# Column sums of h from row sums of x and of the corrections, added up by GpSimd

## What was changed

The sums of h over all rows are no longer read off the corrected groups. They are computed as (sum of all rows of x) times the weights, plus the sum of all corrections. ScalarE, while it copies `raw` to `x_hi`, also sums along the rows (`accum_out`); x stands transposed there, so these are the sums of the columns of x. GpSimd adds each turn's `zz` to `z_sum`, between two scatters. After the last correction VectorE reduces the sums of x, and TensorE does 12 products with the weights and 2 with ones for `z_sum`, all into `pd[0]`. ScalarE's squares wait for the read-back itself instead of VectorE's addition; the loads into buffers 3 to 6 of the second half wait for the finished column sums instead of the last correction.

```diff
+        x_sums = s1("x_sums", [P, KC, G + 1], F32)
+        x_sum = s1("x_sum", [P, KC], F32)
...
+        z_sum = sr("z_sum", [P, 2, D], F32)
...
@@ sync
-                sp.wait_ge(s_z, 2 * U)
+                sp.wait_ge(s_b0, 1)
                 load2(EARLY2, KEPT)
@@ tensor
+                pe.wait_ge(s_ev, TG * G + 1)
+                pe.wait_ge(s_fold, 1)
+                for kc in range(KC):
+                    hi, lo = dT_hi[0][:, kc, :], dT_lo[0][:, kc, :]
+                    pe.matmul(pd[0][:], hi, wc["hi"][:, kc, :], start=kc == 0, stop=False)
+                    pe.matmul(pd[0][:], hi, wc["lo"][:, kc, :], start=False, stop=False)
+                    pe.matmul(pd[0][:], lo, wc["hi"][:, kc, :], start=False, stop=False)
+                pe.wait_ge(s_zt, U)
+                pe.matmul(pd[0][:], ones_ff[:], z_sum[:, 0, :], start=False, stop=False)
+                pe.matmul(pd[0][:], ones_ff[:], z_sum[:, 1, :], start=False, stop=True).then_inc(s_b0, 1)
                 pe.wait_ge(s_a2, G - 2)
...
-                pe.wait_ge(s_fold, 3)
-                pe.matmul(pd[0][:], ones_ff[:], acc1[:, 0, :], start=True, stop=True).then_inc(s_b0, 1)
...
-                pe.wait_ge(s_fold, 5)
+                pe.wait_ge(s_fold, 3)
@@ scalar
-                act.activation(x_hi[:, b, kc, 0:n], raw[:, b, kc, 0:n], ACT.Copy).then_inc(s_xh, 1)
+                act.activation(x_hi[:, b, kc, 0:n], raw[:, b, kc, 0:n], ACT.Copy,
+                               accum_out=x_sums[:, kc, g:g + 1] if isinstance(g, int) else None).then_inc(s_xh, 1)
...
                 if u > 1:
                     act.wait_ge(s_sc[h][u % 2], 16 * (u // 2))
+                    act.wait_ge(s_zt, u - 1)
...
             def square(g, t):
                 n = rows_in(g)
                 if t == 0:
-                    act.wait_ge(s_a1, g + 1)
+                    act.wait_ge(read_back(g), stored(g) if g < G - 2 else 16)
@@ vector
-            def take_sums(g):
-                n, t = rows_in(g), tiles_in(g)
-                dve.wait_ge(read_back(g), stored(g) if g < G - 2 else 16)
-                dve.wait_ge(s_clear, 1)
-                if g > 0:
-                    dve.wait_ge(s_a1, g)
-                dve.tensor_tensor(acc1[0:n, 0:t], acc1[0:n, 0:t], sums_of(g)[0:n, 0:t], ALU.add).then_inc(s_a1, 1)
+            def sum_x():
+                dve.wait_ge(s_xh, KC * G + KC)
+                link(dve.tensor_reduce(x_sum[:], x_sums[:], AX.X, ALU.add))
+                dve.wait_ge(s_z, 2 * U - 1)
+                whole = x_sum[:].unsqueeze(2).to_broadcast([P, KC, P])
+                link(dve.tensor_copy(dT_hi[0][:], whole))
+                dve.tensor_tensor(dT_lo[0][:], whole, dT_hi[0][:].bitcast(F32), ALU.subtract).then_inc(s_fold, 1)
...
-                    if u == U + 1:
-                        take_squares(sums_at(u - 1))
-                    if sums_at(u) is not None:
-                        take_sums(sums_at(u))
                     if u == U:
+                        sum_x()
+                    if U <= u <= U + 1:
                         take_squares(sums_at(u - 1))
...
-                dve.wait_ge(s_a1, G + 1)
-                dve.tensor_tensor(acc1[:, 0:2], acc1[:, 0:2], acc1[:, 2:4], ALU.add).then_inc(s_fold, 1)
-                dve.wait_ge(s_fold, 1)
-                dve.tensor_tensor(acc1[:, 0], acc1[:, 0], acc1[:, 1], ALU.add).then_inc(s_fold, 1)
-                dve.wait_ge(s_fold, 2)
-                dve.tensor_tensor(acc1[:, 0], acc1[:, 0], acc1[:, 4], ALU.add).then_inc(s_fold, 1)
@@ gpsimd
+                def take_z(u):
+                    pool.wait_ge(s_ze, 2 * u + 2)
+                    if u > 0:
+                        pool.wait_ge(s_zt, u)
+                    pool.tensor_tensor(z_sum[:], z_sum[:], zz[:, u % 2], ALU.add).then_inc(s_zt, 1)
+
                 for u in turns():
                     p = pair_at(u)
                     if pair_at(u + 1) is not None:
                         gather(u + 1, 0)
                         gather(u + 1, 1)
                     if pair_at(u - 1) is not None:
                         add_z(u - 1, 1)
+                        take_z(u - 1)
                     if p is not None:
                         add_z(p, 0)
```

More of the change, by code:

```diff
@@ L178, in bass_sage_batchnorm_residual_layernorm_kernel @@
         sr = allocator(right, "right")
-        acc1 = sr("acc1", [P, TG, D], F32)
         acc2 = sr("acc2", [P, TG, D], F32)
@@ L201, in bass_sage_batchnorm_residual_layernorm_kernel @@
         e_count = sg("e_count", [P, 1], F32)
+        acc1 = sg("acc1", [P, TG, D], F32)
         general.close()
@@ L276, in bass_sage_batchnorm_residual_layernorm_kernel @@
         s_sl_end = [sem(f"h_end_loaded{i}") for i in range(3)]
-        s_a1, s_sq, s_a2 = sem("sums_taken"), sem("squares_ready"), sem("squares_taken")
+        s_zt, s_sq, s_a2 = sem("z_taken"), sem("squares_ready"), sem("squares_taken")
         s_fz, s_fzd = sem("dump_cleared"), sem("dump_set")
@@ L1207, in take_squares @@
                 dve.wait_ge(s_sq, TG * g + t)
+                dve.wait_ge(s_clear, 1)
                 if g > 0:
@@ L1327, in _ @@
                 dve.tensor_tensor(squares[:, 0:2], squares[:, 0:2], squares[:, 2:4], ALU.add).then_inc(s_fold, 1)
-                dve.wait_ge(s_fold, 4)
+                dve.wait_ge(s_fold, 2)
                 dve.tensor_tensor(squares[:, 0], squares[:, 0], squares[:, 1], ALU.add).then_inc(s_fold, 1)
@@ L1440, in _ @@
             left = pool.value_load(left_over[0:1, 0:1], min_val=0, max_val=1)
-            pool.memset(acc1[:], 0.0)
+            pool.memset(z_sum[:], 0.0)
             pool.memset(acc2[:], 0.0).then_inc(s_clear, 1)
@@ L1450, in _ @@
             with pool.If(left > 0):
+                pool.memset(acc1[:], 0.0)
                 number(iota_0[:], [[1, P]], 0, 0)
```

## The program it belongs to

```python
summed = jax.ops.segment_sum(x[src], dst, num_segments=n)     # x: 50000 x 512, float32
cnt = jax.ops.segment_sum(jnp.ones((src.shape[0],), x.dtype), dst, num_segments=n)
aggr = summed / jnp.maximum(cnt, 1.0)[:, None]
h = aggr @ W_l.T + b_l + x @ W_r.T
mu = jnp.mean(h, axis=0)
var = jnp.mean(jnp.square(h - mu), axis=0)
h_norm = (h - mu) * jax.lax.rsqrt(var + EPS) * gamma + beta
x = _layernorm(x + jax.nn.relu(h_norm), axis=-1)
```

## The kernel as it stood

| | before |
|---|---|
| median of 3 runs | 2496.44 us (2495.31 to 2500.17) |
| profiled execution, its time | 2497.32 us |
| profiled execution, its span | 2495.6 us |
| busy TensorE / VectorE / ScalarE / GpSimd | 1736.5 / 1958.4 / 1471.0 / 1405.5 us |
| granted TensorE clock, mean | 0.852 |
| HBM traffic | 512.70 MB read, 246.22 MB written |

### One profiled run, no edit

One profiled execution on the slowest core, in us unless ns is written; L12 is line 12 of the kernel. 1 busy time (PEld: TensorE's weight loads), 2 busy tenths in 40 slices (PEclk: granted clock), 3 DMA queues, 4 the chain that ended last, 5 costly groups with the idle time before them and its releaser, 6 DMA issues. The chain is left out here.

```text
span 2495.6 us, 29810 instructions
## 1 busy us (share of the span) xinstructions
PE 1736.5 (70%) x9412; PEld 1411.2 (57%) x9412; DVE 1958.4 (78%) x3473; ACT 1471.0 (59%) x2848; POOL 1405.5 (56%) x688
## 2 busy tenths in 40 slices
PE   7999999999999999999999999998300000000000
PEld 6788888888888888888888888886200000000000
DVE  7846888888888888888888798887778777676666
ACT  4343555555445544555455445544399998888787
POOL 5034555555656655565555655556395655656554
PEclk9999999999999999999999999999655555555555
DMA  5467888888887888888888888888999999999998
GB/s 191 152 225 218 259 268 263 276 243 278 260 279 239 271 283 244 270 271 264 253 272 265 268 258 264 257 271 242 363 403 426 426 426 426 426 426 422 406 419 353
DMA packets 125247, 750.28 MB, mean 301 GB/s; under 512 B 20777, under 2 KB 20777, under 8 KB 65694
## 3 DMA queue, kind: packets, MB, share of 16 engines
q1 hardware_dynamic: 71422, 615.82, 65.5%
q0 software_dynamic: 53664, 132.51, 21.1%
HBM read 512.70 MB, written 246.22 MB: 304 GB/s over the span
## 5 line engine op out<-in xcount | busy, mean ns | idle before, releaser
L603 PE MATMUL pd<-wc_hi,x_hi 128*128 128x512 f32 x1564 | 626.5, 401 | 18.2 <-DVE wc_lo L1018 15.2
L830 ACT ACTIVATE h_out<-pd 128x512 f32<-128x512 f32 x391 | 233.6, 598 | 656.1 <-PE pd L605 656.0
L605 PE MATMUL pd<-wc_hi,x_lo 128*128 128x512 f32 x1564 | 613.0, 392 | 0.0
L604 PE MATMUL pd<-wc_lo,x_hi 128*128 128x512 f32 x1564 | 611.0, 391 | 0.0
L1496 POOL DMA_INDIRECT h_scratch<-zz,si x156 | 317.3, 2034 | 415.8 <-ACT zz L876 187.9
L1521 POOL TENSOR_TENSOR hx<-hx,scale_b 128x2560 f32<-128x2560 f32 (+1 forms) x72 | 338.0, 4706 | 190.3 <-DMA hx<-h_scratch 190.3
L603 PEld LDWEIGHTS pd<-wc_hi,x_hi 128*128 128x128 f32 x1564 | 294.6, 188 | 76.5 <-issue 16.3
L605 PEld LDWEIGHTS pd<-wc_hi,x_lo 128*128 128x128 f32 x1564 | 294.1, 188 | 64.3
L604 PEld LDWEIGHTS pd<-wc_lo,x_hi 128*128 128x128 f32 x1564 | 295.1, 189 | 57.9
L1446 POOL DMA_INDIRECT xn<-x,gi x156 | 293.8, 1883 | 47.7 <-issue 44.0
L978 ACT ACTIVATE hx<-hx,nr,rs 128x512 f32<-128x512 f32 x295 | 214.4, 802 | 65.2 <-DVE nr L1369 65.2
(11 more groups left out here) (259 smaller groups left out, 3498.5 us busy)
## 6 DMA issues: line engine op xcount, KB each, us to landing
raw<-xT_whole SPq DMA_DIRECT2D x78, 1280.0 KB, 7.9
h_scratch<-h_out SPq DMA_DIRECT2D x78, 1280.0 KB, 11.4
hx<-x SPq DMA_DIRECT2D x78, 1280.0 KB, 20.6
hs<-h_scratch SPq DMA_DIRECT2D x76, 1280.0 KB, 8.0
hx<-h_scratch SPq DMA_DIRECT2D x59, 1280.0 KB, 15.4
out<-hx SPq DMA_DIRECT2D x59, 1280.0 KB, 18.1
h_out<-h_scratch SPq DMA_DIRECT2D x18, 1280.0 KB, 15.4
out<-h_out SPq DMA_DIRECT2D x18, 1280.0 KB, 18.1
```

Source lines behind the costliest of these rows:

```text
L603: pe.matmul(pd[i][0:n, :], hi, wc["hi"][:, kc, :], start=kc == 0, stop=False)
L604: pe.matmul(pd[i][0:n, :], hi, wc["lo"][:, kc, :], start=False, stop=False)
L605: last = pe.matmul(pd[i][0:n, :], lo, wc["hi"][:, kc, :], start=False, stop=kc == KC - 1)
L830: act.activation(h_out[0:n, b, t, :], pd[(b + t) % 2][0:n, :], ACT.Copy).then_inc(s_ev, 1)
```

## Timing with the edit

Run time stayed within half a per cent, up by 0.45%.

| | before | after | after / before |
|---|---|---|---|
| median of 7 runs | 2496.44 us | 2509.05 us | 1.0045 |
| span of the profiled execution | 2495.6 us | 2507.3 us | |
| busy VectorE | 1958.4 us | 1849.8 us | |
| busy GpSimd | 1405.5 us | 1563.2 us | |

The changed kernel is slower: the ratio is 1.0045, with a 95% interval of 1.0034 to 1.0056.

The account below looks back on a forecast made before the run. The prediction took TensorE to bound the long stage (busy 1293 of 1300 us) and DMA the second half. Gains of 3 + 3 + 2 = 8 us gave 2488.5 us, range 2479 to 2496.

Parts of the forecast that it names:

- The step that failed: GpSimd's new addition, ahead of a scatter that often waits for zz (5.6 us on average then): estimated 2.6 us, should mostly hide.
- The size of that addition: GpSimd's new addition covers 1024 columns, called half the removed width; from ten multiplies of 512 in 13.17 us, estimated 2.6 us.
- The way named for the other side: GpSimd's addition delays scatters and gathers; 0.2 us per turn reaches TensorE, 16 us over 78 turns, about 2504 us; slower: 0.07.
- 3 + 3 + 2 us: Gains counted for the long stage's xe_lo waits, the late-load wait at its end and the DMA gap; sum 8 us.
- TensorE's waits for `xe_lo`: Long stage: TensorE waited 5.1 us for xe_lo, made by VectorE just behind the removed addition; 3 us counted as gain.
- the wait of 4.5 us behind a late load: End of the long stage: xe_lo wait behind an addition held by a late load; squares still wait, 3 us gain counted.
- The DMA gap: Second half, DMA-bound: an earlier scale only fills a gap of about 2 us at 1815 to 1820; 2 us gain.
- The path from there to the scaling: After the last read-back, VectorE's 2.84 us addition preceded squares and folds; path to scaling at 1791.71 loses about 3.5 us.
- the term set to zero: GpSimd's new addition, estimated at 2.6 us and expected mostly to hide, has no cost in the sum of 8 us.

## Afterwards

### Why the prediction was wrong

The forecast was 2488.5 us, from 2496.44 before; the changed kernel took 2509.05. The main cause: while GpSimd adds `zz` to `z_sum`, VectorE's operations that read two tiles from SBUF stand still for about as long as they overlap, and TensorE, which the first half is bound by, then waits for VectorE. With that addition taken out the kernel took 2482.45 us: the addition costs 26.6 us, and the rest of the change gains 14. With the same addition made by VectorE it took 2487.60.

**The step that failed.** The prediction said that the addition on GpSimd takes about 2.6 us, stands where GpSimd often waits anyway, and should mostly hide. GpSimd did have the time: its waits for the scaled correction fell from 139.2 to 64.0 us in the long stage. But the price was looked for on GpSimd alone. It was paid on VectorE: `x_lo` (the low part of x, which TensorE multiplies) went from 817 to 1030 ns, `xe_lo` (that of the gathered rows) from 685 to 980 and the addition of the squares from 2815 to 3121, 99 us over the first half, close to half of the 214.7 us that the removed additions had taken. What matters there is not the busy sum of VectorE but when it stalls: an addition of squares that took 5.97 us for 2.82 delayed `dT_lo` (the low part of the turned differences), and TensorE stood for 1.70 us. Such stalls, of 1.70 to 1.87 us, came seven times in the first half. The Trainium skill, "SBUF — State Buffer", section "SBUF: two separate sides", says that VectorE and GpSimd share a pair of SBUF ports, taken whole for an instruction, and that a VectorE operation with two SBUF inputs is held off only by a GpSimd operation that reads SBUF. The traces agree on these points: 5.97 us beside the addition, 2.82 us beside memsets that kept GpSimd busy for longer, and 0.69 us for `dT_lo`, which has an input in PSUM, beside either. The section also gives the pair to the operation that starts first; by the starts in the profile that does not hold here, as VectorE's addition began 0.3 us ahead of GpSimd's and was the one that took 5.97 us.

**The size of that addition.** The 2.6 us were worked out from ten multiplies of 512 columns in 13.17 us; it took 2.96 us. It was also called half as wide as the removed one; with 1024 columns for 2560 it is two fifths. These errors are small beside the other one.

**The way named for the other side.** The prediction saw that GpSimd's addition could make the kernel slower, by late scatters and gathers, for 2504 us, with a chance of 0.07. The side was the right one and the mechanism was not: with memsets in place of the addition, which hold GpSimd for 3.4 us a turn and so delay it more, the kernel took 2482.28 us.

**What was right, and its size.** Three gains were forecast, 3 + 3 + 2 us, and each place got faster, by more than was counted; this can be read in the kernel without the addition against the kernel before.
- In the long stage, 3 us were counted for TensorE's waits for `xe_lo`. At the last product of x the kernel without the addition is ahead by 10.1 us, though TensorE's idle time at 400 to 1700 fell only from 6.8 to 0.5 us. A wait cost more than the idle time that the profile shows for it: followed product by product, the kernel before falls behind by 0.83 to 0.87 us at each of seven waits for `xe_lo` of 0.56 to 0.59 us.
- At the end of the stage, 3 us were counted for the wait of 4.5 us behind a late load. From the last product of x to the last correction the lead grows by 4.7 us (10.1 to 14.75). In the changed kernel the same stretch is 33.85 us, for 37.73 before: 3.9 us. Behind it, up to the issue of the last read-backs, which wait for the last scatters to land, 2.4 us of the lead are lost again (14.75 to 12.3); this was in no term of the forecast, and why it is so stays open.
- The DMA gap, 2 us. From the first of the last read-backs being issued to the end it took 730.8 us before (1764.78 to 2495.6), 727.7 us after and 727.5 us without the addition: 3.1 us in the changed kernel. The path from there to the scaling, for which 3.5 us were forecast, got 3.8 us shorter in it, and 3.0 without the addition. From the first scaling to the end all three kernels take 703.6 to 704.6 us, so the runs do not tell the filled gap from the earlier scaling.

So the sum of gains was too small (14 us by the medians, 15.6 in the two profiled executions, for 8), and the term set to zero was 26.6 us.

**What shows of the 26.6 us.** At the last product of x the changed kernel is 26.75 us behind the one without the addition, so the whole price is paid by then. TensorE's idle time at 400 to 1700 accounts for 16.3 us of it (1283.28 against 1299.53 busy), but here too a wait costs more than its idle time. Followed product by product, the changed kernel is 1.75 us ahead at 200 us; it falls behind by 2.0 us at each of the six stalls of about 1.70 us and by 3.5 us at the one of 1.87, 15.5 us together, and almost all the rest comes in some twenty steps of 0.5 to 0.7 us. Behind the stall of 1.87 us, at 868, the granted clock fell from 1.00 to 0.50 at 870 to 872 (1.2 of 2.4 GHz), and eight matmuls came 0.43 us apart instead of 0.23.

**It could be read off the trace of the kernel before.** In its first 60 us GpSimd already splits x and the weights, and VectorE works on the edges. VectorE, then GpSimd (x4 are four instructions in a row):

```profile
32.52 1.89 DVE L1040 SCALAR_TENSOR_TENSOR e_code<-e_loop,e_start 120x625 f32<-120x625 f32 x1
34.33 1.89 DVE L1041 SCALAR_TENSOR_TENSOR e_bad<-e_unsorted,e_start 120x625 f32<-120x625 f32 x1
...
37.18 0.80 DVE L1044 TENSOR_TENSOR e_bad<-e_bad,e_pure 120x625 f32<-120x625 f32 x1
```

```profile
19.95 8.34 POOL L1424 TENSOR_TENSOR x_lo<-raw,x_hi 128x640 fp32r<-128x640 f32 x4 [6.79 <-ACT x_hi L823]
28.25 7.31 POOL L1433 TENSOR_TENSOR wl_lo<-w_raw,wl_hi 128x512 fp32r<-128x512 f32 x4
39.20 6.16 POOL L1424 TENSOR_TENSOR x_lo<-raw,x_hi 128x640 fp32r<-128x640 f32 x4 [3.64 <-ACT x_hi L823]
```

Until 35.56 GpSimd works, and an operation of VectorE on 120x625 with two SBUF inputs takes 1.89 us; at 37.18, with GpSimd idle, one on the same shapes takes 0.80. GpSimd pays too: four `x_lo` of one size take 8.34 us beside such work and 6.16 us beside work with one input. In the second half, where GpSimd multiplies for 442 of the last 704 us, nothing of this shows: VectorE's big operations there take one input from PSUM, and beside a multiply none of them takes more than 0.70 us.

### What to carry to other kernels

GpSimd is not free room for elementwise work while VectorE is busy with operations on two SBUF tiles: price an addition on GpSimd at its length on both engines, and ask which of VectorE's results TensorE is waiting for just then. The same addition was cheaper on VectorE itself (1.22 us a turn against 2.96 us on GpSimd) and made the kernel 2487.60 us, 0.42% faster than the kernel before. Before putting work on GpSimd, look in the trace for a place where both engines already run, and compare one VectorE shape with and without it.

### What the runs showed of the hardware

- The two operations do not share, they take turns: over 7 additions to `acc` before 1700 and 17 `xe_lo` that met GpSimd's addition, VectorE lost 44 us for 45 us of overlap.
- Which of the two waits, the starts in the profile do not settle. Where VectorE's addition to `acc` began 0.3 to 0.5 us ahead (seven times), VectorE stood still and GpSimd kept its 2.95 us; where it began 1.0 and 0.74 us ahead, at 1757 and 1771, VectorE kept its 2.84 us and GpSimd's addition took 4.07 and 4.28. But a VectorE operation of 0.74 us (`xf`) that began 0.80 us ahead, at 1716, took 4.31 us, and GpSimd kept its 2.95.
- GpSimd's memsets left the two-input operations alone, but not `spread`, a comparison with one SBUF tile and a scalar: 0.66 us on average in the 25 places where it met one, 0.35 us otherwise.
